# A four-layer graph-attention kernel: order of turn-buffer passes, ring units and row reading on the vector and scalar engines

### Which function is being tuned?

```python
x = _layernorm(x + _L0_gnn_ref(x, adj, ...))   # e = leaky(s_src + s_dst), masked softmax, attn @ h, elu
x = _layernorm(x + _L1_gnn_ref(x, adj, ...))   # the same with a bias
x = _layernorm(x + _L2_gnn_ref(x, adj, ...))   # 8 heads of q @ k, + edge_bias[adj], leaky, masked softmax, @ v, @ Wp
x = _layernorm(x + _L3_gnn_ref(x, adj, ...))

def _L3_gnn_ref(h, adj, lin_w, lin_b, W_w, a):
    hp = jnp.einsum('bni,oi->bno', h, lin_w) + lin_b
    u, v = hp @ W1.T, hp @ W2.T                # W1, W2 = the halves of W_w
    s = u[:, :, None, :] + v[:, None, :, :]    # 1024 x 1024 x 64
    s = jnp.where(s > 0, s, ALPHA * s)
    e = jnp.einsum('bijf,f->bij', s, a[:, 0])
    e = jnp.where(adj > 0, e, NEG_INF)
    return elu(softmax(e, axis=2) @ hp)
```

### What was edited?

On ACT and DVE a new function `first_of` takes the passes that empty a turn buffer (columns, turned x, q and its low part, the split) out of `ahead`, and is called behind `tiles` and ahead of the slot's ring units; `column_3` goes ahead of the ring units as well. On DVE `last_top`, which reads the finished rows of layer 3, moves from the head of the slot to behind the ring units. Head pairs 0 to 2 are turned 3 slots later and the last pair in the same slot as before; the adjacency rows 0 to 3 are loaded, and so converted, in slots 64, 69, 75 and 81 instead of 52, 67, 73 and 79. The new tensor `top_codes` is not used.

```diff
--- before.py
+++ after.py
@@ -118,14 +118,14 @@
 VW_AT = {last_of(p) + GAP + 7: p + 1 for p in range(HP - 1)}
 END_2 = last_of(HP - 1)
 COPY_AT = {slot_of(TILES_A + 2 * NT * p + 8 * c + 7) + 10 + (p == HP - 1 and c): (p, c) for p in range(HP) for c in range(2)}
-HEADS_AT = {last_of(p) + 10 + (p == HP - 1): p for p in range(HP)}
+HEADS_AT = {last_of(p) + (13 if p < HP - 1 else 11): p for p in range(HP)}
 XT2_AT, SIDE_AT = END_2 + 19, END_2 + 22
 TOP_AT = {20 + 3 * t: t for t in range(1, NT)}
 TOP_ALL_AT = 44
 TOP3_AT = {STEPS.index(16 * T): T for T in range(NT)}
 COPY3_AT = {STEPS.index(16 * T + 13) + 2: T for T in range(NT)}
 LOAD_X_AT = 50
-ADJ_AT = {52: 0, 67: 1, 73: 2, 79: 3, 90: 4, 102: 5, 134: 6, 157: 7}
+ADJ_AT = {64: 0, 69: 1, 75: 2, 81: 3, 90: 4, 102: 5, 134: 6, 157: 7}
 
 
 def of_step(s):
@@ -389,6 +389,7 @@
         mag = sb("mag", [P, 1])
         pick = sb("pick", [P, 64])
         lin3 = sb("lin3", [P, P])
+        top_codes = sb("top_codes", [P, NT])
         top_code = sb("top_code", [P, 2])
         flag = sb("flag", [P, 1], I32)
         warm = sb("warm", [1, 1])
@@ -1043,9 +1044,22 @@
                 if s - ACT_LAG - 1 in TILE_AT:
                     exps(it, TILE_AT[s - ACT_LAG - 1])
 
-            def ahead(a, it, s):
+            def first_of(it, s):
+                for layer in range(2):
+                    if s == BASE[layer] + 26:
+                        x_turned_a(it, layer)
                 if s == 4:
                     column_high(it, 0)
+                if s == BASE[0] + 28:
+                    column_high(it, 1)
+                if s == BASE[1] + 28:
+                    q_high(it, 0)
+                if s == BASE[1] + 29:
+                    q_high(it, 1)
+                if s - Q_LAG in Q_AT:
+                    q_high(it, Q_AT[s - Q_LAG])
+
+            def ahead(a, it, s):
                 if s == 5:
                     values_copy(it, 0)
                 for layer in range(2):
@@ -1054,22 +1068,12 @@
                         copy_out_a(a, layer, (v - 13) // 4)
                     if v == 20:
                         elu_a(a, layer)
-                    if v == 26:
-                        x_turned_a(it, layer)
-                if s == BASE[0] + 28:
-                    column_high(it, 1)
                 if s == BASE[0] + 29:
                     values_copy(it, 1)
-                if s == BASE[1] + 28:
-                    q_high(it, 0)
-                if s == BASE[1] + 29:
-                    q_high(it, 1)
                 if s == BASE[1] + 30:
                     beta_copy(a)
                 if s == BASE[1] + 31:
                     vw_copy(it, 0)
-                if s - Q_LAG in Q_AT:
-                    q_high(it, Q_AT[s - Q_LAG])
                 if s - 2 in VW_AT:
                     vw_copy(it, VW_AT[s - 2])
                 if s in COPY_AT:
@@ -1133,6 +1137,9 @@
                     T, kk = of_step(s)
                     if more:
                         tiles(g + 1, it, s)
+                        first_of(it, s)
+                    if s == 3:
+                        column_3(it)
                     if kk is not None and STEPS[s] + 1 < GROUPS:
                         ring_units(g, STEPS[s] + 1, more)
                     if s == 19 and tail:
@@ -1141,8 +1148,6 @@
                         exp3(g, T - 1)
                     if kk == 3 and T == 0 and tail:
                         exp3(g - 1, NT - 1)
-                    if s == 3:
-                        column_3(it)
                     T = COPY3_AT.get(s)
                     if T:
                         copy_tile3(g, T - 1, it, ("pv3", T - 1))
@@ -1155,6 +1160,7 @@
 
             for s in range(SLOTS):
                 tiles(0, first, s)
+                first_of(first, s)
                 ahead(0, first, s)
             layer3(0, body0, False, True)
             with act.Fori(0, B // 2 - 1) as i:
@@ -1368,11 +1374,21 @@
                 if s - DVE_LAG in TILE_AT:
                     leaky(a, it, TILE_AT[s - DVE_LAG], flagged)
 
-            def ahead(a, it, s):
+            def first_of(a, it, s):
                 if s == 5:
                     column_low(a, it, 0)
                 if s == BASE[0] + 28:
                     column_low(a, it, 1)
+                if s == BASE[1] + 27:
+                    split_low(a, it)
+                if s == BASE[1] + 28:
+                    q_low(a, it, 0)
+                if s == BASE[1] + 29:
+                    q_low(a, it, 1)
+                if s - Q_LAG in Q_AT:
+                    q_low(a, it, Q_AT[s - Q_LAG])
+
+            def ahead(a, it, s):
                 for layer in range(2):
                     v = s - BASE[layer]
                     if v == 19:
@@ -1387,18 +1403,10 @@
                     if v == 24:
                         dve.wait_ge(s_rstd_a, a * 2 + layer + 1)
                         scaled_to((xdup[:, :, 0, :], xdup[:, :, 1, :])[0:layer + 1], zb[:], s_xn_a)
-                if s == BASE[1] + 27:
-                    split_low(a, it)
-                if s == BASE[1] + 28:
-                    q_low(a, it, 0)
-                if s == BASE[1] + 29:
-                    q_low(a, it, 1)
                 if s in TOP_AT:
                     top_of(a, it, TOP_AT[s])
                 if s == TOP_ALL_AT:
                     dve.tensor_reduce(top_code[:, 0:1], no_edge[:], AX.X, ALU.max).then_inc(s_top, 1)
-                if s - Q_LAG in Q_AT:
-                    q_low(a, it, Q_AT[s - Q_LAG])
                 if s - 2 in HEADS_AT:
                     pair_out(a, it, HEADS_AT[s - 2])
                 if s == END_2 + 13:
@@ -1475,19 +1483,19 @@
             def slots(g, it, tail, a, flagged, at):
                 for s in at:
                     T, kk = of_step(s)
-                    if g is not None:
-                        last_top(g, it, s, tail)
                     if a is not None:
                         tiles(a, it, s, flagged)
+                        first_of(a, it, s)
+                    if g is not None and s == 4:
+                        column_3(g, it)
                     if g is not None and kk is not None:
                         if STEPS[s] + 1 < GROUPS:
                             ring_units(g, STEPS[s] + 1, a is not None)
+                        last_top(g, it, s, tail)
                         if kk == 5 and T:
                             blocks_tile3(g, T - 1)
                         if kk == 5 and T == 0 and tail:
                             blocks_tile3(g - 1, NT - 1)
-                        if s == 4:
-                            column_3(g, it)
                         if s == 17 and tail:
                             single_read(it, ("out3", 0), yout[:], rowsum3[:])
                         if s == 18 and tail:
```

### Where does the old version spend its time?

One profiled execution on the slowest core, in us unless ns is written; L12 is line 12 of the kernel. 1 busy time (PEld: TensorE's weight loads), 2 busy tenths in 40 slices (PEclk: granted clock), 3 DMA queues, 4 the chain that ended last, 5 costly groups with the idle time before them and its releaser, 6 DMA issues.

```text
span 8647.4 us, 174562 instructions
## 1 busy us (share of the span) xinstructions
PE 7735.2 (89%) x64374; PEld 3572.8 (41%) x64968; DVE 7484.1 (87%) x10867; ACT 7400.6 (86%) x8641; POOL 1498.6 (17%) x582
## 2 busy tenths in 40 slices
PE   4789989899998989989899898998989989898998
PEld 3535344353443534435343343534435344353442
DVE  4789898888889888898888988988889898988888
ACT  2688888888888888888888888888888888988888
POOL 1212121121211112121121211212112121111000
PEclk7999999999999999999999999999999999999999
DMA  3625244262443625335253352534426254362430
GB/s 74 167 57 139 70 110 106 66 144 62 118 94 81 144 55 120 86 87 135 61 125 86 91 123 59 132 75 101 113 60 146 63 118 96 78 145 53 109 77 19
DMA packets 501427, 830.79 MB, mean 96 GB/s; under 512 B 89890, under 2 KB 155426, under 8 KB 500514
## 3 DMA queue, kind: packets, MB, share of 16 engines
q1 hardware_dynamic: 500514, 818.85, 40.9%
HBM read 76.25 MB, written 4.19 MB: 9 GB/s over the span
## 4 chain that ended last, share of the span: by engine, by line
PE 48%; DVE 24%; issue 15%; ACT 7%; DMA 3%; SPq 1%; DVEq 1%; POOL 0%; ACTq 0%; POOLq 0%
PE psum L870 20%; DVE work L1464 12%; PE psum L783 9%; PE psum L745 8%; PE psum L741 4%; DVE work L1302 3%; ACT work L1126 3%; DVE work L1274 3%; ACT work L984 3%; DMA work<-work 2%; ACT work L993 2%; PE psum L707 1%; PE psum L764 1%; SPq L548 1%; PE psum L685 1%
## 5 line engine op out<-in xcount | busy, mean ns | idle before, releaser
L1126 ACT ACTIVATE work<-v,ucol 128x1024 f32<-128x1024 f32 x3727 | 4024.6, 1141 | 392.4 <-PE psum L870 390.8
L870 PE MATMUL psum<-work,pick 128*32 128x512 f32 x32768 | 3923.9, 605 | 239.0 <-DVE work L1464 93.7
L1464 DVE TENSOR_SCALAR work<-v,ucol 128x1024 f32<-128x1024 f32 x4465 | 3397.7, 815 | 225.7 <-PE psum L870 199.4
L870 PEld LDWEIGHTS psum<-work,pick 128*32 128x32 f32 x32768 | 925.4, 110 | 2487.7 <-issue 2058.5
L1274 DVE CUSTOM_DVE_ANT_0 work<-psum,work 128x1024 f32<-128x1024 f32 x1280 | 1544.9, 1207 | 296.1 <-ACT work L984 267.3
L1302 DVE STREAM_TRANSPOSE work<-work 128x1024 f32<-128x1024 f32 x1280 | 1583.5, 1237 | 71.2 <-DMA work<-work 69.7
L984 ACT ACTIVATE work<-psum,beta 128x1024 f32<-128x1024 f32 x1024 | 1139.4, 1113 | 451.9 <-PE psum L745 394.3
L993 ACT ACTIVATE work<-work,least 128x1024 f32<-128x1024 f32 x1280 | 1463.1, 1143 | 3.6 <-DVE least L1274 3.4
L783 PEld LDWEIGHTS psum<-work,vw 128*64 128x64 f32 x16384 | 877.6, 137 | 613.4 <-issue 604.0
L783 PE MATMUL psum<-work,vw 128*64 128x128 f32 x16384 | 1119.2, 279 | 7.6 <-DMA work<-work 7.6
L741 PE MATMUL psum<-mask,ident_b 128*128 128x512 bf16 x1966 | 647.1, 386 | 443.1 <-DVE least L1274 320.0
(11 more groups left out here) (159 smaller groups left out, 5145.3 us busy)
## 6 DMA issues: line engine op xcount, KB each, us to landing
work<-work SPq DMA_DIRECT2D x2560, 256.0 KB, 4.7
adj_in<-in_adj SPq DMA_DIRECT2D x128, 512.0 KB, 5.0
tile3T<-blocks SPq DMA_DIRECT2D x512, 128.0 KB, 2.7
x_in<-in_x SPq DMA_DIRECT2D x16, 256.0 KB, 4.9
xT_both<-in_xT SPq DMA_DIRECT2D x16, 256.0 KB, 5.8
out<-yout SPq DMA_DIRECT2D x16, 256.0 KB, 2.6
work<-in_WqT SPq DMA_DIRECT2D x1, 128.0 KB
work<-in_WkT SPq DMA_DIRECT2D x1, 128.0 KB
```

The costliest lines, as they stand in the source:

```text
L870: mm = pe.matmul(score3[32 * q:32 * q + 32, cols], pick[:, 15 - kk:47 - kk], ring[u % RING][q][:, cols], start=(kk == 0), stop=(kk == 15), ...
L1126: ins = act.activation(ring[u % RING][q], v3[:], ACT.Relu, bias=ucol[:, 4 * T + q, kk:kk + 1])
L1464: ins = dve.tensor_scalar(ring[u % RING][q], v3[:], ucol[:, 4 * T + q, kk:kk + 1], 0.0, ALU.add, ALU.max)
```

### How long did it take before?

| | before |
|---|---|
| time, median of 3 runs | 8649.71 us (8634.59 to 8650.04) |
| profiled execution, its time | 8649.23 us |
| its span | 8647.4 us |
| PE busy | 7735.2 us (89%) |
| DVE busy | 7484.1 us (87%) |
| ACT busy | 7400.6 us (86%) |
| POOL busy | 1498.6 us (17%) |
| one row reading on DVE (L1415), mean | 1.223 us |
| one transpose on DVE (L1302), mean | 1.237 us |
| one `leaky` pass on DVE (L1274), mean | 1.207 us |
| granted clock of PE, mean | 0.978 |
| chain that ended last | PE 48%, DVE 24%, issue 15%, ACT 7%, DMA 3% |

### What was expected?

The prediction took PE's waiting to count, in two nearly balanced loops coupled by a ring of three buffers. Net 125 us plus 45 us, less about 50 us given back, made 120 us less: 8530 us, range 8430 to 8645.

### What happened to the run time?

The edit saved 1.7% of the run time.

| | before | changed |
|---|---|---|
| time, median | 8642.15 us (4 runs) | 8496.13 us (4 runs, 8479.41 to 8508.5) |
| ratio, 95% interval | | 0.9832 [0.9808, 0.9856] |
| span of the profiled execution | 8647.4 us | 8495.8 us |
| PE, DVE, ACT busy | 7735.2, 7484.1, 7400.6 us | 7806.9, 7445.0, 7388.3 us |

The changed kernel is 146 us faster. DVE and ACT do the same work in the same time (their busy time falls by 39 and 12 us), so what went is waiting. PE's busy time can't be compared: the profile of before lacks 594 of the 2560 matmuls of L741 (x1966 in its page, x2560 after), so part of the 320.0 us of the earlier trace rows is work that was not recorded. The weight loads of that line (PEld) are complete, x2560, in both, so this one wait is compared by them.

What follows compares the result with a forecast made beforehand.

Steps and rivals of the forecast that it cites:

- the row reading: Row-reading slots: moving it into DVE's idle time saves 195 us of PE's waiting, costs 70 us of later reading, net 125 us.
- the forecast's way to the slower side: DVE reaches the row reading 2 us after the ring step's end; PE stands 2 us in 120 slots: 8700 us; slower 0.15.
- Passes ahead of units: Split pass ahead of ring units: half PE's wait and the slow ring step go, 3 us times 15, 45 us.
- given back: Ring units standing behind the releasing passes come later and cost about 50 us.
- The slow ring step behind the split: Ring step behind the split pass ran 3.22 us instead of 1.92; its loss is counted within the 45 us.
- Head pairs later: Heads moved to later slots: counted as zero.
- Conversions later: Conversions moved to later slots: counted as zero.

### Why the total was near and its parts were not

The forecast was 8530 us, 120 us less than before; measured were 146 us less, inside the forecast range. The main cause of the gain is the order of the passes that release a turn buffer. With these passes alone moved ahead of the ring units the kernel took 8540.86 us instead of 8635.83 us, a ratio of 0.9896 [0.9879, 0.9912], or 95 us. The second cause is the place of the head pairs among the score tiles: moved three slots later alone, 8572.2 us, 64 us less. The term that the forecast rested on, the row reading, was worth 38 us alone and nothing beside the rest. The sum came out near because these errors cancelled, which was luck.

**Row reading behind tiles and units: forecast 125 us net, measured 38 us alone.** The forecast summed one row reading, one transpose and one least pass to 3.7 us, found a longest wait of 3.7 us, and put 13 us of waiting a batch down to the row-reading slots. It was the number of slots that failed. By the mean time from the end of one ring step to the end of the next, only one of a batch's eight row-reading slots became clearly shorter with this move alone: slot 92 by 2.8 us, while the others stayed or became up to 0.7 us longer. The rest of the waits for the least pass stood elsewhere: 70 us of them went when the head pairs alone were moved three slots later (320.0 to 250.2 us). PE's wait for that pass fell by 42 us (320.0 to 278.1 us), not by 195 us, and its wait for the row reading rose by 23 us (66.5 to 89.8 us), not by 70 us. DVE lost 225 us of idle time ahead of the row reading and the kernel gained 38 us: most of that idle time was slack, and DVE's waits for a free ring buffer rose by 102 us (199.4 to 301.4 us).

**The same move beside the other parts: no gain.** With the row reading put back at the head of the slot, and all else as changed, the kernel took 8460.08 us, 0.9794 [0.9778, 0.9811] of the kernel before, against 0.9832 [0.9808, 0.9856] for the whole change. The intervals just touch, so how much it costs is uncertain; the 38 us that it gave alone are not there. Beside the other parts the wait for the row reading did rise by 65 us (66.8 to 132.1 us), about the 70 us that the forecast had, but the wait for the least pass fell by only 56 us (378.6 to 322.3 us, by PE's weight loads, whose records are complete in both profiles) where the forecast had 195 us. Slot 92 is 3.1 us shorter with the move (10.09 to 6.98 us); slots 64 and 65 lose more. In slot 64 the low part of q now precedes the row reading. PE waits up to 3.1 us instead of 0.6 us for it, and that slot and the next take 7.02 + 5.65 us instead of 3.58 + 3.74 us. This was not forecast as a reaction of one part to another, though the forecast's way to the slower side, a row reading that starts after a long run of DVE work, is what happened in this one slot.

**Passes ahead of units: forecast 45 us less 50 us given back, measured 95 us.** The split pass was read rightly: PE's wait for it fell from 58.4 to 27.6 us, about the half that was forecast, and slot 63, the slot of the split pass, became 3.2 us shorter with this part alone, where 3 us were forecast. The slow ring step behind the split, which the forecast counted as gone, still ran slow in 7 of 14 batches (13 of 14 before). Two things were wrong. The term left out the column of layer 3, which had the same shape in slot 4: PE's wait for it fell from 30.0 to 9.6 us, and this slot became 2.4 us shorter. The two waits together fell by 51 us, and the matmuls of the ring steps, the same 32768, were busy 33 us less (3923.9 to 3891.3 us); that is most of the 95 us. And nothing was given back: PE's waits for the ring units of DVE and ACT came to 94.7 + 65.9 us after this part and 93.7 + 66.2 us before it. So the ring of three had room for a pass of 1.2 us. The Trainium skill, PSUM — Partial Sum Buffer, section "Engine vs sequencer instructions", says that the queues of ScalarE and VectorE (ACT and DVE here) are strictly first in, first out. The traces agree: in one batch of the kernel before, ACT's part of the split was done at 3273.75 us, but DVE's began at 3277.58 us, when the eight ring units written ahead of it had ended.

**Head pairs later: forecast zero, measured 64 us.** The copies of the heads were ready in time (PE waited 0.8 us for them in all), so the lateness as such is worth nothing: two slots later the kernel took 8640.26 us, a ratio of 1.0006 [0.9996, 1.0016]. What counts is which buffer the next score tile gets, and what PE does meanwhile. Each head pair takes one of two turn buffers, so the tile behind it must reuse the buffer of the tile just ahead, and PE waits for that tile's relu and least pass, 1.1 + 1.2 us. In a slot with a ring step PE has 1.9 us more of other work there than in the old slots (91, 109 and 127) or two slots later, which have no ring step. In one batch the wait was 0.97 us two slots later and 0.24 us three slots later; over the whole span PE's wait for the least pass was 313.0 and 250.2 us, against 320.0 us before. The slots without a ring step on PE are also those in which ACT has ring units ahead of the tile's relu (it began 0.5 us after the tile instead of 0.1 us); how much of the gain is due to that is not shown.

**Conversions later: forecast zero, measured zero,** 0.9999 [0.999, 1.0009].

Still open is why all parts without the row reading's move gave 174 us, where the passes and the head pairs alone add up to 159 us. The difference lies within the intervals. Why slot 66 became 1.0 us shorter with the passes alone is open too.

### What carries over to other kernels?

Where several users share two buffers in turn, an odd guest between two regular ones makes the next tile wait for the tile just written: put it where the producer has other work in between, and check the slot's parity, not only whether its input is ready. A pass that releases such a buffer belongs ahead of bulk work that has slack in a ring. Before a total of waits is multiplied by a count of places, lay the trace out step by step and count at how many places the wait really stands; and measure the parts of a change together as well as alone.

### What did the runs show of the hardware?

A stall of PE cost more than its own length. In the changed kernel PE stood 3.12 us ahead of the ring step of slot 64, 4 us after the end of a wait of 1.93 us for the split pass. The granted clock of the 26 us around it was 0.74, so part of it ran at the lower of the two levels, 1.2 GHz instead of 2.4 GHz, and two ring steps took 3.64 us each. With the row reading at the head of the slot the same work had a clock of 1.00, took 18 us, and its ring steps 1.92 us. It happened in some batches only: slot 65 took 7.09 us in eight of the 14 batches and 3.74 us in six. The split pass shows the same: before the change PE stood 4.03 us for it in 13 of the 14 batches, and the ring step behind took 3.1 to 3.6 us in all 13; with the releasing passes ahead PE stood 1.93 us in 13 batches, and the ring step took 2.8 to 3.2 us in seven of them and 1.92 us in six. The Trainium skill, TensorE: Matmul & The Clock Gate, section "What's actually happening", says that the clock is granted by how busy TensorE has been of late; the granted clocks of the two stretches, 0.74 and 1.00, agree.
